# A graph network's edges in chunks of two rows: a changed order on VectorE and two waits less on GpSimd

## The chip, the cores and the metric

The kernel runs on one core of a Trainium2 chip. Its engines work side by side and meet only through semaphores: TensorE (PE) multiplies matrices, VectorE (DVE) and ScalarE (ACT) work on elements, GpSimd (POOL) issues the indirect transfers (gathers and scatters by a list of indices), and SyncE (SP) issues plain transfers. The metric is the device time of one execution in microseconds, lower is better.

## The reference

12,500 nodes with 32 numbers each, 400,000 edges with 16 numbers each. Cut to what matters:

```python
h = relu(layernorm(x))
edge_mats = (edge_attr_16 @ W_bond + b_bond).reshape(-1, 32, 32)
for _ in range(4):
    msg = einsum('eij,ej->ei', edge_mats, h[dst])      # one 32x32 matrix for each edge
    agg = segment_sum(msg, src, num_segments=12500)
    h = gru_cell(agg, h, W_ih, W_hh, b_ih, b_hh)
x = x + h
h = relu(layernorm(x))
deg = segment_sum(ones, dst);  r = where(deg > 0, rsqrt(deg), 0)
x = x + segment_sum(h[src] * (r[src] * edge_weight * r[dst])[:, None], dst)
```

## The kernel before

**Stages.** The edges are counted and sorted by `src` (to some 480 us of the profiled execution), and 125 iterations of 25 indirect scatters put each edge's record into its place in the table `edges_by_node` (the placing stage, to 6840 us). Four message-passing steps follow (6856 to 27,700 us, each a gather phase and the update of the nodes), then the scatter of the last layer's messages, L1553 ("stage 7", 27,870 to 32,678 us), and their sums.

**Tiles and chunks.** A row of the sorted table is an edge. A tile is 128 rows in four quarters of 32. The edges of one node fill whole chunks of `CH` = 4 rows, so a node's last chunk may have empty rows; a quarter of a tile has `CPT` = 8 chunks, and the table has 3420 tiles. An iteration takes `J3` = 15 tiles, a group `GI` = 4 iterations (60 tiles); a step has 228 iterations in 57 groups.

**One iteration of a step.** SyncE loads the 15 tiles' records (`rec`). GpSimd gathers for each tile the rows of `h` that its edges point at (`h_rows`, L1087, one indirect transfer a tile). VectorE makes `a_masked` (L1124): each edge's 17 numbers (16 and a one for the bias) in the columns of its chunk, zero elsewhere, 17 x 8 = 136 columns a tile. It also spreads the gathered rows by quarter (`h_by_quarter`, L1131). TensorE multiplies the two for each tile (L1276), which gives for each chunk and each of the 17 numbers a sum over the chunk's rows: 136 columns. Three tiles (`GPB`) stand side by side in one PSUM bank, and there are four banks (`RING`). ScalarE copies each bank into `outer_sums` (L1322, 408 columns).

**One group.** In the middle of each iteration TensorE weighs a fourth of the group before (L1241): 17 products of `W_bond`'s blocks with 480 columns, summed in `msg_psum`. VectorE then sums along the chunks of each node with a scan (L1140), TensorE turns the scan around (L1258), ScalarE stores it. In the same group a share of the last layer's degree count is done: one-hots on VectorE (L1152, L1154) and products on TensorE (L1250).

**What sets the order.** Each engine's program is written by hand. GpSimd waits in an iteration for the records (`s_rec`), for the spread that frees the buffer of gathered rows (`s_hb`, the semaphore h_spread), and twice for TensorE (`s_t`, the semaphore outer_in_psum): ahead of the first gather, and ahead of gather `HALF` = 9, for products of the iteration two before. The first two iterations of a step have no wait for `s_t`. There are four buffers of `rec` and of `h_rows`, two of `a_masked` and `h_by_quarter`. VectorE makes `a_masked` of the next iteration and then spreads the rows of the present one; both wait for `s_t`, as their buffers are read by the products two iterations earlier.

Of the kernel before, what the change touches and what calls it, by code (L numbers as in the profile page):

```python
# [26 lines left out]
I32 = mybir.dt.int32  # L27
# [4 lines left out]
P = 128  # L32
STEPS = 4
CH = 4
# [6 lines left out]
J3 = 15  # L41
GI = 4
DIV15 = 4370
GB = 7
JD = 15
# [45 lines left out]
def gnn_program(nc, x, src, dst, attr, weight, w_bond, b_bond, w_ih, w_hh, b_ih, b_hh, out):  # L91
# [23 lines left out]
    GW = GI * NT  # L115
    USES = ((NGR + 1) // 2, NGR // 2)
# [4 lines left out]
    assert T3 * DIV15 < 1 << 24 and all(t * DIV15 >> 16 == t // J3 for t in range(T3))  # L121
# [13 lines left out]
    with outer:  # L135
# [54 lines left out]
        with ExitStack() as sort:  # L190
# [333 lines left out]
            with ExitStack() as c3:  # L524
# [169 lines left out]
                def _(dve):  # L694
# [47 lines left out]
                    def place_r3_b(ch, b):  # L742
# [3 lines left out]
                        ch(dve.tensor_scalar(ti[:], slot[:], float(DIV15), None, ALU.mult))  # L746
# [105 lines left out]
        with lay:  # L852
# [115 lines left out]
            s_rec = [sem(f"rec3_loaded{j}") for j in range(GI)]  # L968
            s_hg = [sem(f"h_gathered{j}") for j in range(GI)]
# [27 lines left out]
            st_rows = st.rearrange("(q i c) d -> i c q d", q=NQ, c=NT)  # L997
            flag_rows = flags.rearrange("(q g c) w -> g (w q) c", q=NQ, c=GW)
            GPB = 3
# [3 lines left out]
            HALF = WEIGH_AT * GPB  # L1003
            KC = K1 * CPT
            with ExitStack() as c7:
                sb, pb = alloc(c7)
                rec = [sb(f"rec3_{j}", [P, J3, W3]) for j in range(GI)]
                hb = [sb(f"h_rows{j}", [P, J3, D]) for j in range(GI)]
# [5 lines left out]
                sct = [sb(f"scan_t{b}", [P, GI, P]) for b in range(2)]  # L1014
                cr = sb("carries", [P, NQ - 1, D])
                crt = sb("carry_tmp", [P, GB, D])
                ct = sb("cat_t", [2 * D + 2, GB, P])
                rz = sb("rz", [P, GB, 2 * D])
                tn = sb("tn", [P, GB, D])
                tw = sb("tw", [P, GB, D])  # L1020
# [3 lines left out]
                px = pb("scan_t_psum", [P, GI, P])  # L1024
# [23 lines left out]
                def _(sp):  # L1048
                    def step(s):
                        def group(n0, ng, b, i, g, past):  # L1050
                            for j in range(GI):
                                sp.wait_ge(s_a, n0 + j + 1)
                                sp.wait_ge(s_hb, n0 + j + 1)
                                sp.dma_start(rec[j][:], rows3[bass.ds(g * GI + j, 1)].rearrange("a p w -> (a p) w")).then_inc(s_rec[j], 16)
# [5 lines left out]
                        for b in range(2):  # L1060
                            sp.wait_ge(s_st[b], s * (16 * GI * USES[b]) + 16 * GI * USES[b])
# [11 lines left out]
                def _(pool):  # L1073
                    def step(s):
# [3 lines left out]
                        def group(n0, ng, b, i, g, past):  # L1078
                            for j in range(GI):
                                pool.wait_ge(s_rec[j], ng * 16 + 16)  # L1080
# [606 lines left out]
```

## Time and profile before

| | us |
|---|---|
| median of 3 runs | 33311.37 (33299.45 to 33313.76) |
| the profiled execution | 33288.36 |
| its span | 33286.6 |
| TensorE busy in it | 12372.3 (37%) |
| VectorE busy | 10407.8 (31%) |
| ScalarE busy | 4488.6 (13%) |
| GpSimd busy | 20121.7 (60%) |
| mean granted clock of TensorE | 0.655 |

The busy times are shares of a span with stages of different kinds, so they say little of any one stage. For GpSimd a busy instruction is the issue of an indirect transfer, not the transfer. The granted clock is a share of TensorE's full 2.4 GHz; 0.5 is 1.2 GHz. A matmul's end in the trace is modelled. In the windows, each engine's busy us and (x instructions) stand in the order TensorE, its weight loads, VectorE, ScalarE, GpSimd.

### The profile page before, as it was taken

Reading aid. Unit: us, or ns where it says so; the run is one execution under the profiler, and the core shown is the slowest. Engines: PE = TensorE matmul, PEld = TensorE weight load, DVE = VectorE, ACT = ScalarE, POOL = GpSimd, SP = SyncE. Lnnn points to the kernel's source line nnn. Section 1 sums busy time; section 2 is a strip of 40 time slices with the busy share of each in tenths; the row PEclk is TensorE's granted clock in tenths of the full one; section 3 lists DMA queues with packets and bytes.
Section 4 is the critical chain, followed back from the end, with each engine's and each line's share of the span. In section 5 each row is a group of like instructions: output and inputs, shape, how many; then the busy total and the mean of one; then the engine's idle time right before and its main releaser. Section 6 shows DMA issues by size and latency. Waiting matters only on the chain. (4 is left out here: it accounts for less than half of the span.)

```text
span 33286.6 us, 248655 instructions
## 1 busy us (share of the span) xinstructions
PE 12372.3 (37%) x67848; PEld 9340.6 (28%) x67849; DVE 10407.8 (31%) x18376; ACT 4488.6 (13%) x9970; POOL 20121.7 (60%) x20823
## 2 busy tenths in 40 slices
PE   5334334334444434444434444444444441000003
PEld 4222222223333333333333333333333331000003
DVE  7555555522222222222222222222222222000006
ACT  4222222201111111111111111111111110000003
POOL 2444444466666656666656666656666666777772
PEclk5666666667777767777767777766777775555555
DMA  4111111111111111111111111111111111111112
GB/s 170 57 60 60 57 60 60 58 24 24 25 24 25 24 21 25 24 25 24 25 22 24 25 24 25 24 22 25 24 25 24 25 23 36 40 40 40 40 40 79
DMA packets 1814384, 1246.56 MB, mean 37 GB/s; under 512 B 1182629, under 2 KB 1744754, under 8 KB 1789679
## 3 DMA queue, kind: packets, MB, share of 16 engines
q1 hardware_dynamic: 583936, 850.03, 8.5%
q0 software_dynamic: 666016, 324.92, 7.2%
q10 hardware_dynamic: 564300, 70.11, 1.4%
q8 instruction: 51, 0.84, 0.0%
q14 instruction: 81, 0.66, 0.0%
HBM read 957.69 MB, written 285.80 MB: 37 GB/s over the span
## 5 line engine op out<-in xcount | busy, mean ns | idle before, releaser
L1087 POOL DMA_INDIRECT h_rows<-h_table,rec x13680 | 12905.2, 943 | 7234.1 <-issue 4170.1
L1276 PE MATMUL outer<-a_masked,h_by_quarter 128*128 128x136 f32 x27360 | 5365.2, 367 | 11271.2 <-DVE h_by_quarter L1131 10328.0
L1276 PEld LDWEIGHTS outer<-a_masked,h_by_quarter 128*128 128x128 f32 x27360 | 5011.9, 268 | 11779.4 <-issue 11622.5
L843 POOL DMA_INDIRECT edges_by_node<-row,place x3125 | 2992.2, 958 | 3253.0 <-DVE row L770 2338.0
L1131 DVE TENSOR_TENSOR h_by_quarter<-h_rows,gates 128x1920 f32<-128x1920 f32 x912 | 1964.5, 2154 | 8280.4 <-DMA h_rows<-h_table,rec 8279.8
L1322 ACT COPY outer_sums<-outer 128x408 f32<-128x408 f32 x4560 | 2098.7, 505 | 17718.3 <-PE outer L1276 10875.5
L1553 POOL DMA_INDIRECT messages_by_bucket<-ms,ix x3420 | 3637.7, 1064 | 1192.1 <-issue 1171.3
L1124 DVE TENSOR_TENSOR a_masked<-rec,gates 128x2040 f32<-128x2040 f32 x912 | 2075.0, 2276 | 4581.5 <-PE outer L1276 3325.7
L1241 PE MATMUL msg_psum<-outer_sums,w_bond_blocks 128*128 128x480 f32 x7752 | 3470.9, 593 | 27.7 <-issue 26.5
L1241 PEld LDWEIGHTS msg_psum<-outer_sums,w_bond_blocks 128*128 128x128 f32 x7752 | 1547.9, 210 | 1402.1 <-issue 1402.1
L631 PE MATMUL nextf<-o_hi,o_lo 128*128 128x98 bf16 x3125 | 497.4, 230 | 3377.6 <-issue 2126.1
L1481 DVE COPY weights_psum<-rec 128x15 f32<-128x15 f32 x228 | 43.6, 191 | 4328.5 <-DMA messages_by_bucket<-ms,ix 4212.2
L631 PEld LDWEIGHTS nextf<-o_hi,o_lo 128*128 128x128 bf16 x3125 | 310.4, 113 | 3763.6 <-issue 3692.4
L638 PE MATMUL plook<-next_free,ot_f 128*128 128x98 f32 x6250 | 1295.0, 337 | 1.6 <-issue 0.2
L1535 PE MATMUL pgb<-ident_f,gsp_by_chunk_of_tile 128*120 128x128 f32 x228 | 61.5, 425 | 3301.6 <-issue 2988.5
L638 PEld LDWEIGHTS plook<-next_free,ot_f 128*128 128x128 f32 x6250 | 1069.8, 237 | 32.0 <-issue 4.6
L805 DVE SCALAR_TENSOR_TENSOR junk<-key_row,key_f,constants_psum 128x128 bf16<-128x128 f32 (+1 forms) x3125 | 1050.1, 396 | 2.1 <-issue 2.1
L686 ACT COPY next_free<-nextf 128x98 f32<-128x98 f32 x1875 | 441.0, 235 | 4452.4 <-remote 3198.1
L1535 PEld LDWEIGHTS pgb<-ident_f,gsp_by_chunk_of_tile 128*120 128x120 f32 x228 | 40.0, 209 | 3321.3 <-issue 3321.3
L1140 DVE TENSOR_TENSOR_SCAN scan<-carry_flags,scan,msg_psum 128x480 f32<-128x480 f32 x228 | 276.7, 1214 | 1984.2 <-PE msg_psum L1241 1044.7
L817 DVE TENSOR_TENSOR slots_times_bucket<-plook,o_hi 128x490 f32<-128x490 f32 x625 | 414.4, 663 | 1328.7 <-PE plook L638 913.5
L621 PE MATMUL nextb<-o_bd,ones_b 128*128 128x490 bf16 x2496 | 816.1, 461 | 0.0
(275 smaller groups left out, 11888.8 us busy)
## 6 DMA issues: line engine op xcount, KB each, us to landing
h_rows<-h_table,rec POOLq DMA_INDIRECT x13680
key_row<-source_keys SPq DMA_DIRECT2D x125, 1600.0 KB
rec<-edges_by_node SPq DMA_DIRECT2D x1140, 157.5 KB
low_key_row<-source_low_keys SPq DMA_DIRECT2D x126, 800.0 KB
carry_flags<-carry_flags SPq DMA_DIRECT2D x285, 240.0 KB
mr<-messages_by_bucket SPq DMA_DIRECT2D x220, 264.0 KB, 2.7
messages_by_bucket<-zeros SPq DMA_DIRECT2D x36, 1600.0 KB, 38.5
chunk_sums<-scan_t ACTq DMA_DIRECT2D x912, 60.0 KB
```

The costliest lines, as they stand in the source:

```text
L621: pe.matmul(nextb[:, 0:SW], ones_b[:], dst_tiles(was + r, S), start=False, stop=False, skip_group_check=True)
L631: last = pe.matmul(nextf[:, 0:HB], o_lo[b][:, s * S + j, :], o_hi[b][:, s * S + j, :], start=False, stop=False, skip_group_check=True)
L638: last = pe.matmul(plook[(b + s) % 2][:, j * HB:(j + 1) * HB], ot_f[b][:, s * S + j, :], nfs[k][:], start=True, stop=True, skip_group_chec ...
L805: last = dve.scalar_tensor_tensor(out=junk[j][:, 0:m, :], in0=by_tile[:, u - m + 1:u + 1, :], scalar=key_f[b][:, u:u + 1], in1=pcon[:, 3 - ...
L843: pool.indirect_dma_start(out=r3, out_offset=bass.IndirectOffsetOnAxis(ap=place[b][:, u:u + 1], axis=0), in_=row[b][:, u, :], in_offset=No ...
L1087: pool.indirect_dma_start(out=hb[j][:, u, :], out_offset=None, in_=ht, in_offset=bass.IndirectOffsetOnAxis(ap=rec[j][:, u, W_DST:W_DST + 1 ...
L1124: dve.tensor_tensor(am[b][:], rec[j][:, :, 0:K1].unsqueeze(3).broadcast_to([P, J3, K1, CPT]), mask_ps.unsqueeze(1).unsqueeze(1).broadcast_ ...
L1131: dve.tensor_tensor(hq[j % 2][:], hb[j][:].unsqueeze(2).broadcast_to([P, J3, NQ, D]), quarter_ps.unsqueeze(1).unsqueeze(3).broadcast_to([P ...
L1241: last = pe.matmul(pm[:, 0:GW], wb[:, k, :], ts[b][:, k, :], start=(k == 0), stop=(k == K1 - 1))
L1276: last = pe.matmul(pt[(j * NB + g) % RING][:, at:at + KC], hq[j % 2][:, u, :, :].rearrange("p q d -> p (q d)"), am[j % 2][:, u, :, :].rear ...
L1322: act.copy(ts[b][:, :, at:at + w].rearrange("p k (u c) -> p u k c", c=CPT), pt[(j * NB + g) % RING][:, 0:GPB * KC].rearrange("p (u k c) -> ...
L1553: pool.indirect_dma_start(out=m2_all, out_offset=bass.IndirectOffsetOnAxis(ap=ix[j][:, u:u + 1], axis=0), in_=ms[j][:, u, :], in_offset=No ...
```

## The change

- **Chunks of two rows.** `CH` is 2 for 4, so a quarter of a tile has 16 chunks, fewer rows are empty, and the table has 3232 tiles for 3420. `a_masked` and a tile's product have 17 x 16 = 272 columns. One product fills a PSUM bank (`GPB` = 1 for 3). An iteration has 16 tiles, a group 2 iterations; a step has 202 iterations in 101 groups. Weighing takes 512 columns for 480, and half of its 17 products stand in each iteration. The number of chunks grows from 109,440 to 206,848, and the tables by chunk with it.
- **VectorE** spreads the gathered rows of the present iteration first and makes `a_masked` of the next one behind that. The buffers of `rec` and `h_rows` stay four (twice `GI`).
- **GpSimd** no longer waits for `s_t`.
- Temporaries of the nodes' update move into `a_masked`'s second buffer; in stage 7 the buffers by iteration are two for four.

```diff
-CH = 4
+CH = 2
-J3 = 15
-GI = 4
-DIV15 = 4370
+J3 = 16
+GI = 2
+TO_ITERATION = 4096
-JD = 15
+JD = 8
...
-            GPB = 3
+            GPB = 1
-            HALF = WEIGH_AT * GPB
...
-                rec = [sb(f"rec3_{j}", [P, J3, W3]) for j in range(GI)]
-                hb = [sb(f"h_rows{j}", [P, J3, D]) for j in range(GI)]
+                rec = [sb(f"rec3_{j}", [P, J3, W3]) for j in range(2 * GI)]
+                hb = [sb(f"h_rows{j}", [P, J3, D]) for j in range(2 * GI)]
...
                                 for u in range(J3):
-                                    if u in (0, HALF) and not (past == 0 and j < 2):
-                                        pool.wait_ge(s_t, n0 * NB + (j * NB + NB + u // GPB))
-                                        hold(pool)
                                     pool.indirect_dma_start(
...
                             for j in range(GI):
+                                spread_h(n0 + j, b * GI + j, i, j)
                                 if j + 1 < GI:
-                                    make_a(n0 + j + 1, ng, j + 1, (j + 1) % 2)
-                                if past == 2 and j == 2:
-                                    add_degrees(g)
-                                spread_h(n0 + j, ng, j)
-                                if past == 2 and j == 0:
-                                    onehots_of_dst(g)
-                            if b == 0 and not last:
-                                make_a(n0 + GI, ng + 1, 0, 0)
+                                    make_a(n0 + j + 1, b * GI + j + 1, i, (j + 1) % 2)
+                                    if past == 2:
+                                        onehots_of_dst(g)
+                                elif b == 0 and not last:
+                                    make_a(n0 + GI, GI, i, 0)
+                            if past == 2:
+                                add_degrees(g)
```

GpSimd's program in the loop over groups, before: one iteration of 15 gathers and the start of the next. Names in brackets are the semaphores waited for; a row with x8 stands for eight alike.

```order
L1081 REGISTER_ALU [waits rec3_loaded1]
L1085 REGISTER_ALU [waits h_spread]
L1087 DMA h_rows<-h_table,rec_1 128x32 [waits outer_in_psum]
L1087 DMA h_rows<-h_table,rec_1 128x32 x8
L1085 REGISTER_ALU
L1087 DMA h_rows<-h_table,rec_1 128x32 [waits outer_in_psum]
L1087 DMA h_rows<-h_table,rec_1 128x32 x5
L1081 REGISTER_ALU [waits rec3_loaded2]
L1085 REGISTER_ALU [waits h_spread]
L1087 DMA h_rows<-h_table,rec_2 128x32 [waits outer_in_psum]
```

The same place in the changed kernel, two iterations of 16 gathers: the waits for outer_in_psum are gone, and nothing stands between an iteration's gathers.

```order
L1086 REGISTER_ALU [waits rec3_loaded1]
L1089 DMA h_rows<-h_table,rec_1 128x32 [waits h_spread]
L1089 DMA h_rows<-h_table,rec_1 128x32 x15
L1085 ISA
L1086 REGISTER_ALU [waits rec3_loaded2]
L1089 DMA h_rows<-h_table,rec_2 128x32 [waits h_spread]
L1089 DMA h_rows<-h_table,rec_2 128x32 x15
```

VectorE's program at the start of a group, before: `a_masked` of the next iteration stands ahead of the spread of the present one.

```order
L1123 ISA [waits rec3_loaded1]
L1124 TENSOR_TENSOR a_masked<-rec_1,gates 128x2040 [waits outer_in_psum]
L1129 ISA
L1131 TENSOR_TENSOR h_by_quarter<-h_rows,gates 128x1920 [waits outer_in_psum,h_gathered0]
L1152 TENSOR_TENSOR dst_low_onehots<-iota_b,gates 128x1920 [waits dst_of_group_counted,dst_keys_in_psum]
L1154 TENSOR_TENSOR dst_bucket_onehots<-iota_b,gates 128x1470
L1123 ISA [waits rec3_loaded2]
L1124 TENSOR_TENSOR a_masked<-rec_2,gates 128x2040 [waits outer_in_psum]
L1131 TENSOR_TENSOR h_by_quarter<-h_rows,gates 128x1920 [waits outer_in_psum,h_gathered1]
```

The same place in the changed kernel: the spread stands first, and `a_masked`, with 4352 columns for 2040, behind it.

```order
L1133 TENSOR_TENSOR h_by_quarter<-h_rows,gates 128x2048 [waits outer_in_psum,h_gathered0]
L1125 ISA [waits rec3_loaded1]
L1126 TENSOR_TENSOR a_masked<-rec_1,gates 128x4352 [waits outer_in_psum]
L1154 TENSOR_TENSOR dst_low_onehots<-iota_b,gates 128x1024 [waits dst_of_group_counted,dst_keys_in_psum]
L1156 TENSOR_TENSOR dst_bucket_onehots<-iota_b,gates 128x784
L1133 TENSOR_TENSOR h_by_quarter<-h_rows,gates 128x2048 [waits outer_in_psum,h_gathered1]
L1124 ISA
L1125 ISA [waits rec3_loaded2]
L1126 TENSOR_TENSOR a_masked<-rec_2,gates 128x4352 [waits outer_in_psum]
```

TensorE's program in the first half of an iteration, before: three products for each wait until a bank has been copied.

```order
L1273 REGISTER_ALU
L1276 MATMUL outer<-a_masked,h_by_quarter 128x136 [waits outer_copied]
L1276 MATMUL outer<-a_masked,h_by_quarter 128x136 x2
L1273 REGISTER_ALU
L1276 MATMUL outer<-a_masked,h_by_quarter 128x136 [waits outer_copied]
L1276 MATMUL outer<-a_masked,h_by_quarter 128x136 x2
L1263 REGISTER_ALU
L1273 REGISTER_ALU [waits h_spread,a_made]
L1276 MATMUL outer<-a_masked,h_by_quarter 128x136 [waits outer_copied]
```

The same place in the changed kernel: one product of 272 columns for each such wait.

```order
L1278 MATMUL outer<-a_masked,h_by_quarter 128x272 [waits outer_copied]
L1275 REGISTER_ALU
L1278 MATMUL outer<-a_masked,h_by_quarter 128x272 [waits outer_copied]
L1275 REGISTER_ALU
L1278 MATMUL outer<-a_masked,h_by_quarter 128x272 [waits outer_copied]
L1241 ISA [waits outer_copied]
L1243 MATMUL msg_psum<-outer_sums,w_bond_blocks 128x512 [waits scanned]
L1243 MATMUL msg_psum<-outer_sums,w_bond_blocks 128x512 x7
L1275 REGISTER_ALU
L1278 MATMUL outer<-a_masked,h_by_quarter 128x272 [waits outer_copied]
```

## Rows read from the trace of the kernel before

**Rows 1.** Windows by stage: start:end, us, busy us (instructions) by engine, granted clock, DMA

```profile
6856.00:11829.00 4973.00, 2193.39 (x9789) 1700.89 (x9789) 1285.14 (x787) 551.78 (x1194) 3226.38 (x3420) 0.71 0.15 24
...
27870.00:32678.00 4808.00, 116.24 (x440) 76.46 (x440) 365.86 (x1468) 32.18 (x55) 3636.68 (x3420) 0.50 0.18 40
```

**Rows 2.** The gather line: ns least/median/most; idle us ahead of it, times

```profile
L1087 POOL DMA_INDIRECT h_rows<-h_table,rec x13680: 938/944/982, 6856.3 to 27456.9; - x199
...
  PE outer L1276: 2416.9, 728
  remote: 636.3, 190
```

**Rows 3.** Timeline of GpSimd, one group: start, us, line, [idle ahead <-releaser]

```profile
9002.45 0.94 POOL L1087 DMA_INDIRECT h_rows<-h_table,rec  x1 [3.35 <-PE outer L1276]
9003.70 0.94 POOL L1087 DMA_INDIRECT h_rows<-h_table,rec  x1 [0.31 <-issue]
...
9054.77 0.94 POOL L1087 DMA_INDIRECT h_rows<-h_table,rec  x1 [3.68 <-remote]
...
9089.57 0.94 POOL L1087 DMA_INDIRECT h_rows<-h_table,rec  x1 [3.54 <-PE outer L1276]
```

**Rows 4.** Timeline of TensorE in the same group

```profile
9033.71 4.37 PE L1276 MATMUL outer<-a_masked,h_by_quarter 128*128 128x136 f32 x18 [10.97 <-DVE h_by_quarter L1131]
...
9041.95 1.55 PE L1276 MATMUL outer<-a_masked,h_by_quarter 128*128 128x136 f32 x12
...
9062.33 3.38 PE L1241 MATMUL msg_psum<-outer_sums,w_bond_blocks 128*128 128x480 f32 x8
```

**Rows 5.** Timeline of ScalarE in the same group

```profile
9048.35 0.50 ACT L1322 COPY outer_sums<-outer 128x408 f32<-128x408 f32 x1 [7.79 <-remote]
9054.02 0.50 ACT L1322 COPY outer_sums<-outer 128x408 f32<-128x408 f32 x1 [5.17 <-remote]
```

**Rows 6.** Timeline of GpSimd at the start of the first step

```profile
6856.27 0.98 POOL L1087 DMA_INDIRECT h_rows<-h_table,rec  x1 [10.80 <-DMA rec<-edges_by_node]
...
6892.53 0.95 POOL L1087 DMA_INDIRECT h_rows<-h_table,rec  x1 [0.30 <-issue]
6899.42 0.94 POOL L1087 DMA_INDIRECT h_rows<-h_table,rec  x1 [5.95 <-remote]
```

**Rows 7.** Timeline of TensorE at the start of the first step

```profile
6878.57 6.41 PE L1276 MATMUL outer<-a_masked,h_by_quarter 128*128 128x136 f32 x30 [176.60 <-DVE h_by_quarter L1131]
```

**Rows 8.** Timeline of ScalarE at the start of the first step

```profile
6887.34 0.50 ACT L1322 COPY outer_sums<-outer 128x408 f32<-128x408 f32 x1 [6.50 <-issue]
6897.84 0.50 ACT L1322 COPY outer_sums<-outer 128x408 f32<-128x408 f32 x1 [10.00 <-remote]
```

**Rows 9.** Windows of the placing stage: no scatters, 25 scatters, the pause

```profile
546.80:575.30 28.50, 18.95 (x105) 12.95 (x103) 27.53 (x94) 12.04 (x32) 0.00 (x0) 0.80 0.28 95
3073.20:3104.50 31.30, 8.36 (x39) 4.95 (x39) 15.70 (x53) 3.55 (x9) 23.95 (x25) 0.58 0.14 46
3104.50:3123.10 18.60, 12.24 (x63) 7.71 (x64) 12.62 (x43) 8.01 (x24) 0.00 (x0) 0.70 0.28 85
```

**Rows 10.** The page: busy tenths in 40 slices, and two groups of VectorE

```profile
DVE  7555555522222222222222222222222222000006
...
DMA  4111111111111111111111111111111111111112
...
L1131 DVE TENSOR_TENSOR h_by_quarter<-h_rows,gates 128x1920 f32<-128x1920 f32 x912 | 1964.5, 2154 | 8280.4 <-DMA h_rows<-h_table,rec 8279.8
...
L1124 DVE TENSOR_TENSOR a_masked<-rec,gates 128x2040 f32<-128x2040 f32 x912 | 2075.0, 2276 | 4581.5 <-PE outer L1276 3325.7
```

**Rows 11.** The scatter line of stage 7: durations in ns (least/median/most)

```profile
L1553 POOL DMA_INDIRECT messages_by_bucket<-ms,ix x3420: 954/959/1969, 27869.6 to 32677.5; - x190
```

**Rows 12.** Transfers: xcount, KB each, us from issue to landing

```profile
g_by_chunk<-zeros SPq DMA_DIRECT2D x8, 1600.0 KB, 33.2
```

More of the change, by code:

```diff
@@ L115, in gnn_program @@
     GW = GI * NT
+    TB = 128
+    NTB = GW // TB
+    assert GW % TB == 0 and NT % TB == 0 and GW <= 512
     USES = ((NGR + 1) // 2, NGR // 2)
@@ L120, in gnn_program @@
     assert T3 * P < BIG and T2 * P < BIG and HB <= P and HB * D <= 7 * 512 and NGR % 2 == 1 and NRUN % 4 == 0
-    assert T3 * DIV15 < 1 << 24 and all(t * DIV15 >> 16 == t // J3 for t in range(T3))
+    assert T3 * TO_ITERATION < 1 << 24 and all(t * TO_ITERATION >> 16 == t // J3 for t in range(T3))
     r3 = nc.dram_tensor("edges_by_node", [T3 * P, W3], F32).ap()
@@ L965, in _ @@
                     steps_v[0] += ch.n
-            s_rec = [sem(f"rec3_loaded{j}") for j in range(GI)]
-            s_hg = [sem(f"h_gathered{j}") for j in range(GI)]
+            s_rec = [sem(f"rec3_loaded{j}") for j in range(2 * GI)]
+            s_hg = [sem(f"h_gathered{j}") for j in range(2 * GI)]
             s_fl = [sem(f"carry_flags_loaded{b}") for b in range(2)]
@@ L1013, in gnn_program, with of_tail @@
                 sc = [sb(f"scan{b}", [P, GW]) for b in range(2)]
-                sct = [sb(f"scan_t{b}", [P, GI, P]) for b in range(2)]
+                sct = [sb(f"scan_t{b}", [P, NTB, P]) for b in range(2)]
                 cr = sb("carries", [P, NQ - 1, D])
[L1016 to L1020, printed above, removed]
+                tail = am[1][:].rearrange("p u k c -> p (u k c)")
+                def of_tail(at, m, rows=P):
+                    return tail[0:rows, GB * at:GB * (at + m)].rearrange("p (h d) -> p h d", h=GB)
+                crt, tn, tw = (of_tail(k * D, D) for k in range(3))
+                rz = of_tail(3 * D, 2 * D)
+                ct = of_tail(5 * D, P, 2 * D + 2)
                 sums = ts[0][:].rearrange("p k c -> p (k c)")[:, 0:HG * D].rearrange("p (h d) -> p h d", d=D)
@@ L1256, in turn_scan @@
                             hold(pe)
-                            for t in range(GI):
-                                last = pe.transpose(px[0:NT, t, :], sc[b][:, t * NT:(t + 1) * NT], ident_f[:])
+                            for t in range(NTB):
+                                last = pe.transpose(px[0:TB, t, :], sc[b][:, t * TB:(t + 1) * TB], ident_f[:])
                             last.then_inc(s_tr, 1)
@@ L1316, in group @@
                                 for g in range(NB):
[L1317 removed]
+                                    if g == NB - 3 and j == 1 and past == 2:
                                         store(ng - 2, b, s * USES[b] + i - 1, g_ - 2)
@@ L1376, in gnn_program @@
                 fx = [sb(f"fx{r}", [P, J3]) for r in range(GI)]
-                gl = [sb(f"gl{b}", [P, GI, P]) for b in range(2)]
+                gl = [sb(f"gl{b}", [P, NTB, P]) for b in range(2)]
                 fl = [sb(f"carry_flags7_{b}", [P, GW]) for b in range(2)]
@@ L1380, in gnn_program @@
                 gpm = sb("gsp_by_chunk_of_tile", [P, GI, NT])
-                gc = [sb(f"gc{b}", [P, GI, P]) for b in range(2)]
+                gc = [sb(f"gc{b}", [P, NTB, P]) for b in range(2)]
                 sv = sb("span_rows", [P, NQ, D])
@@ L1533, in spread @@
                         hold(pe)
-                        for j in range(GI):
-                            last = pe.transpose(pgb[0:NT, j, :], gpm[:, j, :], ident_f[:])
+                        gpm_blocks = gpm[:].rearrange("p j (b k) -> p (j b) k", k=TB)
+                        for j in range(NTB):
+                            last = pe.transpose(pgb[0:TB, j, :], gpm_blocks[:, j, :], ident_f[:])
                         last.then_inc(s_gtb, 1)
```

94 lines of the change are left out of this document (47 added, 47 removed).

## The prediction

> **What bounds the kernel now.** I read the windows by stage first. The gather phases of the four message-passing steps hold three fifths of the span. One is 4973 us, with GpSimd busy for 3226 us and TensorE for 2193 us, so neither is full [rows 1]. The last stage with scatters is 4808 us with GpSimd at 3637 us and everything else nearly idle. So GpSimd, whose gathers cannot be made faster by the others, is the engine to follow, and the question is what lies between its gathers.
>
> The list of waits of the gather line answers that. A gather takes 938 to 982 ns whatever runs beside it, and its idle time apart from issue is 2416.9 us behind TensorE's outer products and 636.3 us behind an unnamed semaphore [rows 2]. In the timeline a gather starts 1.25 us after the one before (9002.45, 9003.70), and a group of four iterations lasts 9089.57 - 9002.45 = 87.12 us: 60 gathers x 1.248 = 74.9 us, and 12.2 us of pauses [rows 3]. 57 groups x 87.12 = 4966 us, which is the phase. These pauses are what the change removes in GpSimd's program.
>
> The next look is why GpSimd waits at all, since TensorE is idle for more than half of the time. Take the iteration at 9033.71. Its last 12 matmuls run from 9041.95 to 9043.50 [rows 4]. ScalarE's copies of these two groups of products start at 9048.35 and 9054.02 [rows 5]: about 5.6 and 10.5 us after the matmuls' rows end, and the second only 2.9 us after GpSimd's gathers stop (9054.77 less the pause of 3.68 gives 9051.09). ScalarE was idle and does nothing else here. So TensorE's results are not announced while GpSimd issues gathers in a row.
>
> The start of a step shows the same without the two waits, because the kernel leaves them out in its first two iterations: that is the changed GpSimd program in small. GpSimd issues 30 gathers from 6856.27 to 6893.48 and restarts at 6899.42 after a pause of 5.95 [rows 6]. TensorE's 30 matmuls (five groups of products) have rows from 6878.57 to 6884.98 [rows 7]. The second and third copies come at 6887.34 and 6897.84 [rows 8]; by the rows the third group was ready near 6882.4, so its copy is 15.4 us late and comes 4.4 us after the last gather.
>
> The sorting stage, which the change hardly touches, has it a third time with scatters in place of gathers: without scatters an iteration takes 28.5 us with 105 matmuls, 3.7 in a microsecond. While 25 scatters run (31.3 us) TensorE gets only 39 matmuls through, and in the 18.6 us after them 63 [rows 9]. So 31.3 us of indirect transfers in a row let through 39 / 3.7 = 10.6 us of TensorE's work and hold the rest.
>
> **The change part by part.** Gathers: 3232 tiles for 3420, 188 x 1.248 = 235 us less per step, 938 us in all. Left alone, a group of the new kind is 32 gathers x 1.248 = 39.94 us, 101 to a step. The present time corresponds to 4966 / 101 = 49.17 us a group, so everything depends on whether a new group pauses for less or more than 9.2 us.
>
> TensorE: a product now has 272 columns where three of 136 stood together, one for each gather, as before. At the full clock 12 matmul rows (6 products) of 136 take 1.55 us, 0.26 a product, so 0.52 for 272 at most and 0.46 if a part of each is fixed; I take 0.49. Weighing took 3.38 us for 4 products of 480 columns, 0.845 each [rows 4], 0.86 to 0.90 for 512. A group has 32 x 0.49 + 17 x 0.86 = 30.3 us. That fits into 40 us if it can run beside the gathers. Before it was 60 x 0.26 + 17 x 0.845 = 30 us for 87 us: the same work now falls on less than half the time, because 17 weighings come with every 32 gathers and each column of the product carries fewer edges.
>
> VectorE: a_masked has 4352 elements for 2040, 2276 x 2.13 = 4.9 us; the spread 2048 for 1920, 2154 x 1.07 = 2.3 us [rows 10]. Two of each, a scan and half as many one-hots give some 18 us a group, under 40. The new order lets a spread go ahead of a_masked instead of 2.3 us behind it: up to 2.3 us off an answer to GpSimd at the end of a pause, which is not added, since the pause is filled by TensorE's backlog. ScalarE copies 32 times at under 0.5 us: 16 us. Neither engine bounds.
>
> GpSimd's waits: with them gone, it stops only when its four row buffers are full, that is on h_spread of four iterations back. A spread in an even iteration stands behind the scan on VectorE, which needs the weighing in the middle of TensorE's previous iteration; the spread after it needs the end of that iteration, half an iteration later. So when GpSimd is released, TensorE has only some 4 us left to the next release, which fits into the time in which its signals still pass, and GpSimd gets two iterations, 32 gathers and 40 us, in a row. Of the 30.3 us of work a burst lets through 10.6 us [rows 9], and in the held part perhaps a little more: one group of 6 matmuls in the 5.67 us between the two late copies [rows 5], against 0.78 us at full speed, is a share of 0.14, so 4.1 us in the 29.3 us that remain. The rest has to run with GpSimd stopped, after a delay of 2.9 us [rows 3, 5] to 4.4 us [rows 6, 8]. The group is 39.94 + 2.9 + 30.3 - 14.7 = 58.4 us at the low end and 39.94 + 4.4 + 30.3 - 10.6 = 64.0 us at the high end. I take 60, nearer the low end, because the gather rows and not the scatter rows are the same code. 101 x (60 - 49.17) = 1094 us a step, **4376 us** in four.
>
> Other stages: the scatters were 4808 / 57 = 84.35 us for a group of 60 [rows 1], 1.406 each, of which 0.96 + 0.30 is the usual interval [rows 11]. If the excess belongs to scatters, 3232 x 1.406 = 4544 (264 less); if it belongs to groups (84.35 - 75.6 = 8.7 each), 101 x (40.3 + 8.7) = 4949 (141 more). Middle: 60 less. The larger table of chunk rows (206848 rows of 128 bytes for 109440) means some 8 more clearing transfers of 33.2 us [rows 12]. They lie in the first slice, where VectorE's counting is 7 tenths busy and the DMA engines 4 tenths [rows 10]: nothing, or 266 us if that cover failed and they ran one by one. The update of the nodes and the last sums keep their instructions.
>
> Sum: the profiled execution's 33288 + 4376 - 60 = 37,604, against a median of 33,311 for the runs shown (0.07% above it): **37,600 us**.
>
> **The rivals.** Each is 404 groups times its distance from 49.17 us, less 60.
> 1. The other side, faster: GpSimd really runs free. If TensorE's signals pass beside gathers as VectorE's do, a group is 39.94 us, and the time 33288 - 404 x 9.23 - 60 = 29,500. It decides when a group's pauses fall below 9.2 us. For it: all compute engines have less than 40 us of work per group, and in the scatter stage GpSimd never pauses though TensorE works a little there. Against it: the three stretches above.
> By the Trainium skill, "SBUF — State Buffer", section "Who interferes with whom", transfers never contend with a compute engine, and TensorE and ScalarE wait for nobody; by that rule this rival would be the forecast. The late copies in this trace (15.4 us in rows 8) disagree with the use of it here.
> 2. Held, but in bursts of 16: if the spreads come apart, each 19.97 us burst lets through its own 10.6 us and the drain is paid twice: 39.94 + 2 x 2.9 + 30.3 - 21.2 - 2.6 = 52.2 to 39.94 + 2 x 4.4 + 30.3 - 21.2 = 57.8 us. At 55: 35,600. For it: today's bursts of 9 and 6 get most of their work through.
> 3. Nothing of TensorE's work passes beside gathers: 39.94 + 4.4 + 30.3 + 2.3 = 76.9 us, 44,400. Against it: the 10.6 us that pass in the sorting stage, and the prompt first copies of each burst.
> 4. The waits only move to h_spread at the same price, about 49 us: no change.
>
> **How the numbers follow.** Forecast (57 to 66 us a group, its own range 36,400 to 40,000) 0.54; rival 2 (50 to 57) 0.18; rival 3 and all above 66 us 0.09; rival 4 within 0.2%, about what a measurement of this kernel can tell from no change, 0.03; rival 1 and all cases between it and the present time 0.16. Slower is 0.54 + 0.18 + 0.09 = 0.81. The range leaves out the faster cases (0.16) and the top of rival 3 (0.05): from 33,200 to 41,500, a group of 49 to 69.6 us; the 266 us of clearing lie inside it.
>
> **What would show it.** The gather line's idle time should move from TensorE to VectorE's spread, with pauses of some 20 us every 32 gathers, a gather still at 0.94 us, and TensorE's idle time before outer products naming ScalarE's copies or nothing. Copies should come promptly for some 10 us of a burst, then rarely. The scatter stage should be within 264 us below and 141 above 4808. I am wrong if runs of gathers follow each other with pauses under 5 us, or if ScalarE's copies follow TensorE within a microsecond in the middle of a burst: then what holds the signals today is not GpSimd's gathers in a row but the waits themselves.

## The result, and the profile after

| | us | ratio to before |
|---|---|---|
| before, median of 8 runs | 33300.48 (33288.39 to 33313.76) | |
| the changed kernel, median of 8 runs | 39961.6 (39919.66 to 39996.01) | 1.200 [1.1987, 1.2013] |
| its profiled execution | 39940.51, span 39938.7 | |

The changed kernel is 20% slower: 6652 us between the two spans, of which 4316 had been forecast (4376 in the gather phases, less 60). The time lies in the range, some 2,400 us above the forecast.

The first view is again the list of waits of the gather line (durations in ns; then the idle time ahead of it and how often). It answers to [rows 2].

```profile
L1089 POOL DMA_INDIRECT h_rows<-h_table,rec x12928: 938/944/982, 6848.0 to 34297.9; - x199
...
  DMA rec<-edges_by_node: 10742.3, 396
  issue: 3908.6, 12532
```
A gather still takes 938 to 982 ns. The idle time behind TensorE (3053 us in [rows 2], with the unnamed part) is gone, and 10742.3 us stand behind the load of an iteration's records in its place, in 396 waits of 27.1 us in the mean. A step waits ahead of its first gather, again after its first 96 gathers, and from there on after every 32, once in each group. The windows by stage answer to [rows 1]: the gather phase of the first step (without its last 32 gathers), and the scatters of stage 7.

```profile
6848.00:13430.00 6582.00, 3505.05 (x10795) 2045.92 (x10796) 1718.17 (x978) 1206.60 (x3255) 3018.97 (x3200) 0.74 0.13 21
34759.60:39327.80 4568.20, 215.14 (x792) 141.52 (x792) 431.96 (x1400) 57.91 (x99) 3478.06 (x3232) 0.50 0.22 48
```
From its first gather to the end of its last, the phase of the first step grew from 4959 to 6638 us, and the four together by 6,706 us; the scatter stage shrank from 4808 to 4568 us. In GpSimd's timeline (the first gather behind each pause) the rows answer to [rows 3]:

```profile
9070.60 0.94 POOL L1089 DMA_INDIRECT h_rows<-h_table,rec  x1 [26.36 <-DMA rec<-edges_by_node]
...
9137.55 0.94 POOL L1089 DMA_INDIRECT h_rows<-h_table,rec  x1 [27.32 <-DMA rec<-edges_by_node]
...
9203.26 0.94 POOL L1089 DMA_INDIRECT h_rows<-h_table,rec  x1 [26.07 <-DMA rec<-edges_by_node]
...
9269.42 0.94 POOL L1089 DMA_INDIRECT h_rows<-h_table,rec  x1 [25.34 <-DMA rec<-edges_by_node]
```
Between two of these rows lie 32 gathers in a row. Three groups take 9269.42 - 9070.60 = 198.8 us, 66.27 each. 404 groups of 66.27 us against 228 of 87.12 would be 6,910 us more; the phases measured 6,706, since the first three groups of a step share one pause and the last has none behind it. The ends of the four steps add 192 us: from the end of a step's last gather to the first transfer of the nodes' update lie 82 us in place of 35, in which TensorE still works off what was left (in the first step it is busy for 66 us there in place of 25). With 240 less in stage 7 the sum is 6,658, against 6652 measured.

What ScalarE sees of TensorE in the first of these groups (gathers from 9070.60 to 9110.23) answers to [rows 5, 8]:

```profile
9081.35 0.39 ACT L1324 COPY outer_sums<-outer 128x272 f32<-128x272 f32 x1 [0.17 <-PE outer L1278]
9085.59 0.39 ACT L1324 COPY outer_sums<-outer 128x272 f32<-128x272 f32 x1 [3.86 <-remote]
9109.50 0.39 ACT L1324 COPY outer_sums<-outer 128x272 f32<-128x272 f32 x1 [23.52 <-remote]
9113.70 0.39 ACT L1324 COPY outer_sums<-outer 128x272 f32<-128x272 f32 x1 [3.82 <-remote]
```
The copies are prompt for 11 us of the run, to 9081.35; the one at 9085.59 starts 3.9 us after TensorE's row of its product ends. The next one starts 23.5 us later, just ahead of the last gather's end, and the one behind it 3.5 us after that end. From there they follow TensorE again. TensorE's own rows of the same group (its last product before the hold, its first after it, the weighing, and the next iteration) answer to [rows 4, 7]:

```profile
9086.03 0.72 PE L1278 MATMUL outer<-a_masked,h_by_quarter 128*128 128x272 f32 x2 [2.55 <-ACT outer_sums L1324]
9109.93 1.27 PE L1278 MATMUL outer<-a_masked,h_by_quarter 128*128 128x272 f32 x2 [23.18 <-issue]
...
9120.03 8.59 PE L1243 MATMUL msg_psum<-outer_sums,w_bond_blocks 128*128 128x512 f32 x18
...
9128.90 4.68 PE L1278 MATMUL outer<-a_masked,h_by_quarter 128*128 128x272 f32 x18
```
It has nothing to do from 9086.75 to 9109.93, since each product needs a bank that ScalarE has copied. And VectorE (a row that waits for the degree count that TensorE ended at 9082.03, then the scan and the spread at the group's end):

```profile
9103.20 0.26 DVE L1162 TENSOR_TENSOR node_d<-node_d,scan_t_psum 128x98 f32<-128x98 f32 x1 [28.19 <-remote]
...
9129.02 1.28 DVE L1142 TENSOR_TENSOR_SCAN scan<-carry_flags,scan,msg_psum 128x512 f32<-128x512 f32 x1 [10.63 <-PE msg_psum L1243]
...
9130.33 2.28 DVE L1133 TENSOR_TENSOR h_by_quarter<-h_rows,gates 128x2048 f32<-128x2048 f32 x1
```
The count is seen at 9103.20, 21 us late, in the middle of the run of gathers. So TensorE's results are not stopped altogether; they come through one at a time, many microseconds apart. The start of the first step, with 96 gathers in a row to 6967.58, shows the same at length: from 6880.78 to 6979.73 the copies come one at a time, 4 to 7 us apart, the last three of them after the run's end.

SyncE's rows tell what the gather at 9137.55 waits for:

```profile
9130.48 0.58 SPq L1060 DMA_DIRECT2D carry_flags<-carry_flags  x1
9131.40 1.04 SPq L1058 DMA_DIRECT2D rec<-edges_by_node  x2
```
SyncE loads a group's flags (L1060) only when VectorE's scan is done, and the next group's two loads of records (L1058) stand behind that in its program. The scan ends at 9130.30, and both loads are out by 9132.45, before the spread at 9130.33 has ended (9132.61). The spread whose buffers they need ended at 9075.01 already. A load lands some 5 us after its issue, and the gather starts.

The windows of this group (the run, the pause, then the hold and three parts of the pause; after the five engines the granted clock) show what that costs:

```profile
9070.60:9110.23 39.63, 13.90 (x52) 8.27 (x51) 4.67 (x5) 4.29 (x12) 30.18 (x32) 0.71 0.10 13
9110.23:9137.55 27.32, 21.93 (x63) 12.90 (x63) 13.07 (x7) 8.29 (x23) 0.01 (x1) 0.79 0.17 32
...
9086.75:9109.90 23.15, 0.01 (x1) 0.00 (x0) 0.26 (x1) 0.39 (x1) 17.58 (x19) 0.51 0.11 13
9109.90:9118.00 8.10, 4.31 (x8) 2.41 (x9) 4.30 (x1) 2.02 (x6) 0.34 (x1) 0.50 0.01 2
9118.00:9128.90 10.90, 10.90 (x28) 5.55 (x28) 0.39 (x1) 1.16 (x3) 0.00 (x0) 0.84 0.00 0
9128.90:9137.55 8.65, 7.02 (x31) 5.23 (x30) 8.38 (x6) 5.11 (x14) 0.00 (x0) 1.00 0.52 100
```
TensorE gets 13.90 us of work done beside the 32 gathers and 21.93 us in the pause of 27.32. In the hold its granted clock falls to 0.51, and in the first 8 us of the pause it is 0.50 (1.2 GHz) with 8 matmuls in all; it stays there to about 9121 and is at 1.00 again from 9122 on.

### The profile page after: what moved, and what is told of

Read it like the earlier page. It is cut to its first block and busy times, and to the rows that moved or that the text cites. A ratio compares the mean times of both kernels' runs of the same rounds, so it can differ in the third digit from the quotient of the medians.

```text
span 39938.7 us, 288643 instructions
## 1 busy us (share of the span) xinstructions
PE 18013.4 (45%) x73252; PEld 10964.5 (27%) x73253; DVE 12333.1 (31%) x19156; ACT 7249.3 (18%) x18558; POOL 19255.3 (48%) x19883
## 5 line engine op out<-in xcount | busy, mean ns | idle before, releaser
L1089 POOL DMA_INDIRECT h_rows<-h_table,rec x12928 | 12196.6, 943 | 14650.9 <-DMA rec<-edges_by_node 10742.3
L1278 PE MATMUL outer<-a_masked,h_by_quarter 128*128 128x272 f32 x25856 | 8172.1, 462 | 12628.1 <-issue 8063.5
L1278 PEld LDWEIGHTS outer<-a_masked,h_by_quarter 128*128 128x128 f32 x25856 | 5326.2, 219 | 15213.7 <-issue 9141.4
L1324 ACT COPY outer_sums<-outer 128x272 f32<-128x272 f32 x12928 | 4747.8, 389 | 21860.8 <-remote 10502.2
L1126 DVE TENSOR_TENSOR a_masked<-rec,gates 128x4352 f32<-128x4352 f32 x808 | 3787.9, 4688 | 9419.1 <-remote 8152.3
L1243 PE MATMUL msg_psum<-outer_sums,w_bond_blocks 128*128 128x512 f32 x13736 | 6241.5, 609 | 12.1 <-ACT outer_sums L1324 12.1
L1556 POOL DMA_INDIRECT messages_by_bucket<-ms,ix x3232 | 3479.2, 1076 | 1111.8 <-issue 1090.1
L1243 PEld LDWEIGHTS msg_psum<-outer_sums,w_bond_blocks 128*128 128x128 f32 x13736 | 2726.6, 199 | 3140.4 <-issue 3030.3
L1142 DVE TENSOR_TENSOR_SCAN scan<-carry_flags,scan,msg_psum 128x512 f32<-128x512 f32 x404 | 517.1, 1280 | 5018.9 <-PE msg_psum L1243 5018.9
L1133 DVE TENSOR_TENSOR h_by_quarter<-h_rows,gates 128x2048 f32<-128x2048 f32 x808 | 1841.5, 2279 | 121.2 <-DMA h_rows<-h_table,rec 121.2
```

What stands on the lines that cost most here:

```text
L1089: pool.indirect_dma_start(out=hb[r][:, u, :], out_offset=None, in_=ht, in_offset=bass.IndirectOffsetOnAxis(ap=rec[r][:, u, W_DST:W_DST + 1 ...
L1126: dve.tensor_tensor(am[b][:], rec[r][:, :, 0:K1].unsqueeze(3).broadcast_to([P, J3, K1, CPT]), mask_ps.unsqueeze(1).unsqueeze(1).broadcast_ ...
L1133: dve.tensor_tensor(hq[j % 2][:], hb[r][:].unsqueeze(2).broadcast_to([P, J3, NQ, D]), quarter_ps.unsqueeze(1).unsqueeze(3).broadcast_to([P ...
L1142: dve.tensor_tensor_scan(sc[b][:], fl[b][:], pm[:, 0:GW], sc[1 - b][:, GW - 1:GW], ALU.mult, ALU.add).then_inc(s_scan, 1)
L1243: last = pe.matmul(pm[:, 0:GW], wb[:, k, :], ts[b][:, k, :], start=(k == 0), stop=(k == K1 - 1))
L1278: last = pe.matmul(pt[(j * NB + g) % RING][:, at:at + KC], hq[j % 2][:, u, :, :].rearrange("p q d -> p (q d)"), am[j % 2][:, u, :, :].rear ...
```

## The experiments

Each set of runs has runs of the kernel before beside it, on its own chip (medians 33,247, 32,877, 33,166 and 33,010 us in the order of the sets below); ratios are to these. The changed kernel's is 1.200.

### 1. GpSimd's two waits put back

```diff
                                 for u in range(J3):
+                                    if u in (0, J3 // 2) and not (past == 0 and j < 2):
+                                        pool.wait_ge(s_t, n0 * NB + (j * NB + NB + u // GPB))
+                                        hold(pool)
                                     pool.indirect_dma_start(
```

> The changed kernel with GpSimd's two waits for outer products put back (ahead of gathers 0 and 8 of each iteration). Theory H (TensorE is held while gathers follow each other for more than some 15 us, so the lost time comes from the missing waits): runs of gathers of 10 us let the work through, four pauses of about 3 us a group, a group of 49 to 56 us in place of 66.2, and 33,000 to 36,000 us in all. Rival S (size: a group now has 36 us of TensorE's work and a chain of its own, whatever GpSimd does): 39,500 us or more, since waits are only added.

Measured: 34616.99 us, ratio 1.041 [1.0393, 1.0427]. The gather line's waits:

```profile
L1092 POOL DMA_INDIRECT h_rows<-h_table,rec x12928: 938/944/982, 6864.4 to 29025.0; - x199
...
  PE outer L1281: 4955.3, 730
```
Waiting costs 4955.3 us here, twice what the same waits cost before, and yet 5,300 us are gained. Theory H holds and S falls: the same tiles, products and order on VectorE, 13% faster by waits that were added. What is left, 4.1%, is the price of the other two parts under these waits.

### 2. The kernel before without its two waits

```diff
-                                    if u in (0, HALF) and not (past == 0 and j < 2):
-                                        pool.wait_ge(s_t, n0 * NB + (j * NB + NB + u // GPB))
-                                        hold(pool)
```

> The kernel before (chunks of four rows) with only GpSimd's two waits left out. Theory H: runs of gathers of 30 and more with pauses of 15 us and more between them; a group of 60 gathers takes 95 to 110 us in place of 87.1, the time 35,000 to 38,500 us. Rival S: the waits were worth at most the 3053 us of idle time that the gather line shows behind them, so 30,300 to 33,300 us.

Measured: 36766.55 us in one run, ratio 1.106. The gather line's waits, and ScalarE's copies within a run of 30 gathers that goes from 9071.50 to 9108.73:

```profile
L1084 POOL DMA_INDIRECT h_rows<-h_table,rec x13680: 939/947/983, 6841.5 to 30892.9; - x199
...
  DMA rec<-edges_by_node: 6208.6, 451
```
```profile
9082.99 0.50 ACT L1319 COPY outer_sums<-outer 128x408 f32<-128x408 f32 x1 [5.67 <-PE outer L1273]
9113.09 0.50 ACT L1319 COPY outer_sums<-outer 128x408 f32<-128x408 f32 x1 [29.60 <-remote]
```
This is the same picture in chunks of four rows: a copy 29.6 us after the one before, 4.4 us after the run's last gather, a group of two such runs in 102 us for 87.1. Theory H holds here too, and S falls. The waits looked like 3053 us of loss in the profile; without them the kernel loses 3,519.

### 3. Half of the weighing

```diff
-                            for k in range(K1 * part // GI, K1 * (part + 1) // GI):
+                            for k in ((0, 1, 2, 3), (4, 5, 6, 7, K1 - 1))[part]:
```

> The changed kernel with 9 of the 17 weighing products of a group (the output lacks the other 8 of the 17 numbers of an edge). Theory H with a backlog (the pause is the part of TensorE's work that did not pass beside the gathers): 8 products x 0.9 = 7 us less of work, a pause of about 19 us in place of 26.3, and about 2,900 us less in all (36,700 to 37,700). Rival C (the pause is a chain of fixed lengths: late signal, outer products, scan, spread, load of records): only the half of the products that stands in that chain counts, 4 us or less, so 38,300 us or more.

Measured: 37414.15 us in one run, ratio 1.125. The waits of the gather line:

```profile
  DMA rec<-edges_by_node: 8285.8, 396
```
The pause shrank from 27.1 to 20.9 us (8285.8 / 396), 6.2 us for 7 us of work taken out. A chain of fixed lengths would allow 4 us or less, so it is the backlog.

### 4. The old order on VectorE

```diff
-                                spread_h(n0 + j, b * GI + j, i, j)
                                 if j + 1 < GI:
                                     make_a(n0 + j + 1, b * GI + j + 1, i, (j + 1) % 2)
+                                spread_h(n0 + j, b * GI + j, i, j)
```

> The changed kernel with VectorE's order put back: a_masked of the next iteration (4.69 us) ahead of the spread in the first iteration of a group. Theory H with a backlog: TensorE works through the longer answer, so the group grows by less than 2 us, and the time stays below 40,800 us. Rival C (chain): GpSimd is released 4.7 to 7 us later in every group, 41,800 to 42,800 us.

Measured: 40791.05 us in one run, ratio 1.227, 830 to 900 us above the changed kernel, 2.1 to 2.2 us a group. This lies at the upper edge of what the backlog allowed (40,800 us; its 2 us a group are passed a little) and at less than half of what the chain would cost. But rival C could not have come true here, because the spread isn't what releases GpSimd: in one pause of this run both loads of records are issued from 9070.69 on, the gather restarts at 9076.89, and the spread runs only from 9076.65 to 9078.93. So this run shows what a later spread costs TensorE, which then waits 7.2 us for it, and does not decide between H and C; that rests on experiment 3. The new order is worth these 2 us here; the rest of the 4.7 us is covered.

### 5. Plain transfers from GpSimd's queue and from SyncE

```diff
-                                    pool.indirect_dma_start(
-                                        out=hb[r][:, u, :], out_offset=None, in_=ht,
-                                        in_offset=bass.IndirectOffsetOnAxis(ap=rec[r][:, u, W_DST:W_DST + 1].bitcast(I32), axis=0)
-                                    ).then_inc(s_hg[r], 16)
+                                    pool.dma_start(hb[r][:, u, :], ht[u * P:(u + 1) * P]).then_inc(s_hg[r], 16)
```

> The changed kernel with each gather replaced by a plain transfer of the same size that GpSimd issues from its own queue (a tile of 128 consecutive rows of the table of h; the rows that the edges point at are left out). Theory G (TensorE is held by GpSimd making the descriptors of its transfers, whatever they are): runs of 32 issues again, ScalarE's copies more than 10 us apart in the second half of a run, pauses of 20 us and more; at a similar 1.25 us an issue some 39,000 to 41,000 us. Theory I (only the indirect form holds it): copies follow TensorE within 2 us, pauses under 10 us, under 34,000 us.

In the second kernel GpSimd's loop is empty and SyncE issues them behind its load of the records:

```diff
+                                for u in range(J3):
+                                    sp.dma_start(hb[b * GI + j][:, u, :], ht[u * P:(u + 1) * P]).then_inc(s_hg[b * GI + j], 16)
```

> The same plain transfers, one for each tile, issued by SyncE; GpSimd issues nothing in the gather phases (the rows that the edges point at are left out). Theory G: TensorE is not held; a group is TensorE's 36 us of work plus the chain of scan, spread and load of about 9 us at most, 38 to 48 us, so 28,700 to 33,000 us in all. Theory T (the traffic of many small packets to and from the memory holds TensorE, whoever asks for it): copies come late again and a group stays above 60 us, over 37,500 us.

Measured: 26437.55 us (0.804) and 26384.39 us (0.803), one run each. A window of one group, from GpSimd's queue:

```profile
9010.23:9042.67 32.44, 30.66 (x112) 19.18 (x111) 17.61 (x12) 12.51 (x34) 16.59 (x33) 1.00 0.21 43
```
And from SyncE's:

```profile
9031.94:9065.00 33.06, 31.40 (x107) 19.48 (x106) 16.66 (x12) 11.73 (x32) 0.00 (x0) 0.95 0.23 42
```
TensorE is busy 30.66 of 32.44 us at a granted clock of 1.00: it bounds the group, with twice the bytes in each second (43 GB/s against 21). In 130 us of these runs the queues move 14,128 and 28,519 packets, against 7,048 in the changed kernel. Theory T falls. For G, a run of 32 plain issues is a weak test, as it lasts only 17 us, little more than what gathers leave free. The start of the first step is a better one, with 96 plain issues in a row:

```profile
6787.03 50.86 POOL L1089 DMA_DIRECT2D h_rows<-h_table  x96 [10.58 <-DMA rec<-edges_by_node]
```
```profile
6828.72 7.26 ACT L1321 COPY outer_sums<-outer 128x272 f32<-128x272 f32 x16 [6.94 <-PE outer L1275]
```
42 us into this run sixteen copies follow each other at TensorE's pace, 0.45 us each. At the same place in the changed kernel, beside 96 gathers, they are 4 to 7 us apart. So G falls in the form that was written: a plain issue by GpSimd holds nothing. But the plain issue is also shorter:

```profile
L1089 POOL DMA_DIRECT2D h_rows<-h_table x12928: 534/534/857, 6787.0 to 20839.2; - x199
```
0.53 us for 0.94. Two expectations were missed. Theory I's pauses of under 10 us are 16.4 us in the mean, as GpSimd's 32 issues need only half of a group that TensorE bounds. And SyncE's kernel is faster than the 28,700 us that 36 us of TensorE's work a group allowed: with the clock at 0.95 the same work takes 31.4 us. So these runs show that neither the traffic nor GpSimd's issuing as such holds TensorE; that the indirect form does it is what is left, and a plain issue drawn out to 1.25 us was not run.

### 6. The order on VectorE alone, in the kernel before

```diff
                             for j in range(GI):
+                                spread_h(n0 + j, ng, j)
                                 if j + 1 < GI:
                                     make_a(n0 + j + 1, ng, j + 1, (j + 1) % 2)
                                 if past == 2 and j == 2:
                                     add_degrees(g)
-                                spread_h(n0 + j, ng, j)
```

> The kernel before with only VectorE's new order (the spread ahead of the next a_masked), GpSimd's waits kept. Theory H: TensorE gets the spread rows 2.2 us sooner in the iterations where both were waiting, 0 to 4.5 us of a group's 87.1, so 32,250 to 33,250 us. Rival: a_masked then comes as much later to the iteration behind, and nothing or a loss remains: 33,200 to 33,800 us.

Measured: 32913.58 us, ratio 1.0009 [1.0, 1.0018]: no change that matters, so nothing remains, as the rival had it. (The time itself lies in the interval of theory H only because this chip ran the kernel before in 32,877 us; the ratio decides.)

### 7. More waits, and waits for earlier products

Four kernels with chunks of two rows as changed, and one of chunks of four. The first differs from experiment 1 in one line:

```diff
-                                    if u in (0, J3 // 2) and not (past == 0 and j < 2):
+                                    if u % 4 == 0 and not (past == 0 and j < 2):
```

> The changed kernel with a wait for outer products ahead of every fourth gather. Theory H: in runs of 5 us everything passes beside the gathers, and what remains is eight late or short waits a group of 1 to 3 us each: 39.9 + 8 to 24 us, so 48 to 60 us a group and 33,000 to 37,500 us. Rival L (what costs is the delay of 3 to 4 us of the first signal after a run, however short the run): 39.9 + 8 x 3.5 = 68 us a group and 40,000 us or more.

The next two take its waits for a product 8 and 16 earlier, and the last one takes experiment 1's two waits for a product 8 earlier:

```diff
-                                        pool.wait_ge(s_t, n0 * NB + (j * NB + NB + u // GPB))
+                                        pool.wait_ge(s_t, n0 * NB + (j * NB + NB // 2 + u // GPB))
```

```diff
-                                        pool.wait_ge(s_t, n0 * NB + (j * NB + NB + u // GPB))
+                                        pool.wait_ge(s_t, n0 * NB + (j * NB + u // GPB))
```

> The changed kernel with a wait ahead of every fourth gather, but each for an outer product eight earlier than in the kernel with such waits before, so that GpSimd may be half an iteration further ahead. Theory H (pauses are needed only so that TensorE's work gets through; with waits every 5 us a run that outlasts the free 15 us ends soon): fewer waits bind, a group of 45 to 50 us in place of some 51, 31,500 to 33,500 us. Rival P (the further GpSimd may run, the longer its runs, and the more is held): as with two waits or worse, 52 us or more a group, 34,300 us and up.

> The same with each wait for an outer product sixteen earlier, a whole iteration more of lead. Theory H: 44 to 50 us a group, 31,200 to 33,500 us. Rival P: runs of 16 and more gathers, 55 to 64 us a group, 35,500 to 39,200 us.

> The changed kernel with two waits an iteration (ahead of gathers 0 and 8), each for an outer product eight earlier than where they were first put back: the lead of the fastest kernel so far with half of its waits. If the lead is what matters (GpSimd stopped early for work that was not late): 46 to 49 us a group, a ratio of 0.965 to 0.995 to the kernel before. If the number of waits matters (a run must end soon after TensorE is held): runs of 16 and more and some 50 to 53 us a group, a ratio of 1.01 to 1.05.

And in the kernel before, `if u % GPB == 0` for `if u in (0, HALF)`:

> The kernel before with a wait ahead of every third gather (five in an iteration in place of two). Theory H: runs are shorter, copies come sooner, but each wait that binds costs 1 to 3.5 us; a group of 84 to 92 us against 87.1, a ratio of 0.98 to 1.04. Rival L (each run, however short, is followed by the full delay of 3 to 4 us): 20 pauses of 3.5 us, 145 us a group, a ratio above 1.3.

| kernel | us | ratio to before |
|---|---|---|
| chunks of two, 2 waits (experiment 1) | 34616.99 | 1.041 [1.0393, 1.0427] |
| 2 waits, 8 products earlier | 33960.21 | 1.028 [1.0261, 1.0299] |
| 4 waits | 33779.4 (one run) | 1.027 |
| 4 waits, 16 products earlier | 32799.98 | 0.989 [0.9872, 0.9905] |
| 4 waits, 8 products earlier | 32374.02 | **0.976 [0.9744, 0.9776]** |
| chunks of four, 5 waits | 33705.85 | 1.0165 [1.0148, 1.0182] |

Either change alone, more waits or more lead, brings 1.041 only to 1.027 or 1.028; both together bring it to 0.976, and still more lead costs again (0.989). Theory H's figures hold in the four kernels for which it gave some, and those of rivals L and P fall, though the last step (0.989) goes the way that P had it. With two waits and more lead, the ratio of 1.028 is the one expected if the number of waits matters. In the kernel before, more waits without more lead cost 1.65%.

The fastest kernel's GpSimd (the rows behind a wait) and the windows of its two iterations:

```profile
9042.89 0.94 POOL L1092 DMA_INDIRECT h_rows<-h_table,rec  x1 [4.37 <-remote]
...
9046.64 0.95 POOL L1092 DMA_INDIRECT h_rows<-h_table,rec  x1 [0.30 <-PE outer L1281]
...
9066.53 0.94 POOL L1092 DMA_INDIRECT h_rows<-h_table,rec  x1 [3.97 <-remote]
...
9090.34 0.94 POOL L1092 DMA_INDIRECT h_rows<-h_table,rec  x1 [4.02 <-remote]
```
```profile
9042.89:9066.53 23.64, 16.92 (x49) 10.34 (x49) 8.99 (x4) 6.02 (x19) 15.10 (x16) 0.86 0.15 23
9066.53:9090.34 23.81, 18.48 (x63) 11.72 (x63) 5.53 (x3) 5.88 (x18) 15.08 (x16) 0.86 0.08 11
```
In this group a run is 16 gathers and a pause 4.0 us, 47.45 us a group, below the 49.17 that the break-even needed. TensorE's clock is 0.86. With two waits and the same lead, the pauses are 8.01 and 4.69 us and the group 52.06 us:

```profile
9039.74 0.95 POOL L1092 DMA_INDIRECT h_rows<-h_table,rec  x1 [5.48 <-PE outer L1281]
...
9067.43 0.95 POOL L1092 DMA_INDIRECT h_rows<-h_table,rec  x1 [8.01 <-PE outer L1281]
...
9091.80 0.95 POOL L1092 DMA_INDIRECT h_rows<-h_table,rec  x1 [4.69 <-PE outer L1281]
```
## Why the prediction was right, and where it was not

**The direction was right, and so was its cause, TensorE's results held beside runs of gathers. The way in which GpSimd is stopped and released was not.** The forecast rested on the start of a step, where the kernel before already ran 30 gathers without the two waits. Experiments 1 and 2 show that taking the waits out makes both kernels slower, by 15% and 10.6%, and putting them back restores most of it. Rival 1 (29,500 us, signals beside gathers as free as VectorE's) is refuted.

By the Trainium skill, "SBUF — State Buffer", "Who interferes with whom", transfers never contend with a compute engine. Used here as a rule on when TensorE's results are seen, it agrees with the trace for plain transfers (a group at TensorE's own 32.44 us) and not for the indirect ones (a copy 23.5 us late).

**Runs of 32 gathers** came as forecast in the groups shown, so rival 2 (runs of 16) fell, but not for the forecast's reason. It had GpSimd stop when its four row buffers are full, and restart on VectorE's spread, behind which the idle time would stand. GpSimd stops because the next records are not loaded: their load waits in SyncE's program behind the scan, and both loads of a group go out together, which gives two iterations in a row. That the forecast's path gave the same 32 is luck. The 7.25 us from the scan's end (9130.30) to the gather (9137.55) are named nowhere in the forecast; TensorE works on beside them.

**What passes beside a run** was put at 10.6 to 14.7 us and is 13.90. The 10.6 us were not TensorE's time: they were worked out from a pace of the sorting stage at which VectorE is busy 27.53 of 28.5 us, while TensorE was busy 8.36 us beside the scatters [rows 9]. **The delay after a run** was put at 2.9 to 4.4 us and is 3.5 in this group. **TensorE's work** of a group was put at 30.3 us at the full clock and is 30.66 where nothing holds it (experiment 5).

**The term that was too small is what the backlog costs.** I let "the rest" run with GpSimd stopped at full speed, 15.6 to 19.7 us; it takes 21.93. In the hold of 23 us the clock is at its lower level (0.51), and so it is in the first 11 us of the pause; in the first 8 of these, four products come one after the other behind late copies. TensorE is busy 35.83 us in the group for 30.66 of work, 5.2 us more; by the forecast's own formula, 39.94 + 3.5 + 35.83 - 13.90 = 65.4 us, against 66.95 for this group, 66.27 in the mean of three and 60 forecast. The four gather phases came out 6,706 us longer for the 4,376 forecast, which is 2,330 of the miss of 2,400. The trace before had the rows for it (matmuls in 4.37 us for 18 at the start of each iteration, 1.55 for 12 at its end, [rows 4]); I took the duration of the fast ones for all. So had [rows 1]: 2193.39 / 57 = 38.5 us of TensorE in a group, where the forecast works out 30.

**Smaller terms hid some of this.** A group of 66.27 us lies above the forecast's high end of 64.0 and just above its own 57 to 66; 404 such groups would have passed its 40,000 us. That the total stayed inside is luck: a step has fewer pauses than groups, and stage 7 gave 240 us and not 60. The ends of the steps, put at nothing, cost 192 us.

**Stage 7** came out 240 us shorter, near the end of 264 less: 4568 / 3232 = 1.413 us a scatter against 1.406, so its excess over the usual interval belongs to scatters, not to groups.

```profile
L1556 POOL DMA_INDIRECT messages_by_bucket<-ms,ix x3232: 952/961/2093, 34759.6 to 39327.8; - x191
```
The clearing of the larger tables costs nothing that can be seen: the first gather of the first step starts at 6848.0 us in the one trace and at 6856.3 in the other.

**What stays open** is why. TensorE's row ends are modelled, so the rows cannot tell whether TensorE finishes late or its signal travels late; every reader of it (ScalarE at 9109.50, VectorE at 9103.20) sees the same. By the Trainium skill, "Perfetto Trace Analysis", section "Tensor Engine Instruction (MATMUL, LD_WEIGHTS)", the profiler estimates this end, and the semaphore is pushed only when PSUM has acknowledged the writes; no run here shows that step. An indirect issue with fewer descriptors, and a plain one slowed to the same interval, would tell more; neither was run.

## What to carry to other kernels

A wait whose idle time is large in the profile may be what keeps the rest running, so before taking one out, look for a stretch of the same trace where it is already absent. When an engine waits for a load, look in the issuing engine's program for what that load stands behind: here it was a scan, and not the buffer. Beside runs of indirect transfers, look at the consumer's row (the copy), not at TensorE's, to see when its results are there; if they come late, break the runs with waits that bind only when TensorE has fallen behind, and choose their number and their lead together. A backlog is priced at the clock that the engine has after the wait, not at the clock of its best rows.

## What the runs showed of the hardware that was not expected

- Plain transfers of the same size leave TensorE alone, whether GpSimd's queue (0.53 us an issue) or SyncE issues them: its clock is 1.00 in a group of 32.44 us with 43 GB/s of traffic, and 0.95 in one of 33.06 us with 42. Copies are prompt 42 us into a run of 96 plain issues.
- Beside indirect gathers (0.94 us, every 1.25 us) TensorE's results come promptly for about the first 11 to 15 us of a run of 40, then one at a time, up to 23 us apart, in order, also in the middle of the run (9103.20). Beside 96 gathers they come 4 to 7 us apart.
- In the group shown, pauses of 4 us after every 16 gathers keep it at 47.45 us; without them 32 gathers are followed by a pause of 27 us.
